# A static schedule of three engines made with other settings: patience, idle holding, two modelled costs

## The diff under test

The host's planning run is made with other settings. The patience, 0.3 us before, is now each of 0.1, 0.15, 0.2 and 0.3 us, with four rounds each (six before) that begin from an even spread of 0.45 us per PE task (0.6 before); the best modelled end of the sixteen rounds gives the lists. The rule by which ACT or DVE was left idle in the plan for a more urgent task that was soon to come is gone. The passes of the first four transposes are modelled with 0.12 us in place of 0.06. A change of kind on PE costs 0.09 us in the model as before, but the passes of N now count as of the same kind as the values' matmuls. Nothing else of the program changes: the same instructions, in other orders on ACT, DVE and PE where the plan comes out otherwise.

```diff
--- before.py
+++ after.py
@@ -26,8 +26,9 @@
 
 STEPS = [(c, p, mt) for c in range(NCH) for p in range(PAIRS) for mt in range(4 * c + 4)]
 NSTEP = len(STEPS)
-AHEAD, PATIENCE = 60, 0.3
-ROUNDS, HOLD = 6, 0.15
+AHEAD = 60
+PATIENCE = (0.1, 0.15, 0.2, 0.3)
+ROUNDS = 4
 EXP_FIXED = 300
 
 
@@ -251,7 +252,7 @@
                   "B": [("BL",) + lab[1:]], "O": [("Z", n // 4 * PAIRS + PAIRS - 1)], "F": [("E", ("T", NT + n)), n == 0 and ("WR", 7)]}[what]
             of += [("dma", "w" + what.lower() + "ab"[(lab[2] // 4 if what in "KQ" else lab[2])])] if (
                 what in "KQ" and n == 0) or (what == "V" and n < 4) else []
-            us = {"T": 0.06, "N": 0.08, "B": 0.14}.get(what, 0.216) * (k1 - k0)
+            us = {"T": 0.12 if what == "T" and n < 4 else 0.06, "N": 0.08, "B": 0.14}.get(what, 0.216) * (k1 - k0)
             task("pe", k, us, *((of + [bank(groups.index(lab))]) if k0 == 0 else []))
             if k1 == PASSES[what]:
                 task("end", ("D", lab), 0.0, k)
@@ -337,15 +338,13 @@
                     stack.pop()
         return late
 
-    def run(late, seen):
-
+    def run(late, patience):
 
         left = {k: len(of) for k, (_, _, of) in tasks.items()}
         ready = {k: 0.0 for k in tasks}
-        could, coming, order = {}, {}, {}
+        could, order = {}, {}
         for e in ("act", "dve"):
             could[e], order[e] = [], []
-            coming[e] = sorted((seen[k], k) for k in tasks if tasks[k][0] in (e, "any") and k in seen)
         begun, pe_at, mode = set(), {}, None
 
         heads = {what: [(i, k) for i, k in enumerate(pe) if k[0] == what][::-1] for what in "SVG"}
@@ -384,7 +383,7 @@
             first = min([q[-1][0] for q in heads.values() if q], default=0)
             for what, q in heads.items():
                 if q and left[q[-1][1]] == 0 and q[-1][0] < first + AHEAD:
-                    wait = PATIENCE if q[-1][0] > first else 0.0
+                    wait = patience if q[-1][0] > first else 0.0
                     starts.append((max(free["pe"] + wait, ready[q[-1][1]]), "pe" + what))
             for engine in could:
                 if could[engine]:
@@ -392,21 +391,15 @@
             t, engine = min(starts)
             if engine[:2] == "pe":
                 k = heads[engine[2]].pop()[1]
-                t += 0.09 if k[0] != mode else 0.0
-                mode, pe_at[k] = k[0], t
+
+                tiling = "V" if k[0] == "G" and k[1][0] == "N" else k[0]
+                t += 0.09 if tiling != mode else 0.0
+                mode, pe_at[k] = tiling, t
                 free["pe"] = t + tasks[k][1]
                 finish(k, free["pe"] + 0.17)
                 continue
             k = min((k for k in could[engine] if ready[k] <= t), key=lambda k: (late[k], ready[k]))
             end = t + length(k, engine)
-            soon = coming[engine]
-            while soon and (soon[0][1] in begun or soon[0][0] <= t):
-                soon.pop(0)
-            hold = [at for at, u in soon[:12] if at < end - HOLD and u not in begun and late[u] < end
-                    and late[u] < late[k]]
-            if hold and late[k] > end + 1.0:
-                free[engine] = hold[0]
-                continue
             for e in could if tasks[k][0] == "any" else [engine]:
                 could[e].remove(k)
             begun.add(k)
@@ -414,13 +407,15 @@
             free[engine] = end
             finish(k, end + 0.12)
         assert len(begun) == sum(e in ("act", "dve", "any") for e, _, _ in tasks.values())
-        return free["pe"], order, pe_at, ready
-
-    best, pe_at, seen = None, {k: 0.6 * i for i, k in enumerate(pe)}, {}
-    for _ in range(ROUNDS):
-        end, order, pe_at, seen = run(latest(pe_at), seen)
-        if best is None or end < best[0]:
-            best = end, order, sorted(pe_at, key=pe_at.get)
+        return free["pe"], order, pe_at
+
+    best = None
+    for patience in PATIENCE:
+        pe_at = {k: 0.45 * i for i, k in enumerate(pe)}
+        for _ in range(ROUNDS):
+            end, order, pe_at = run(latest(pe_at), patience)
+            if best is None or end < best[0]:
+                best = end, order, sorted(pe_at, key=pe_at.get)
     return best[1]["act"], best[1]["dve"], best[2]
 
 
```

## The program it belongs to

```python
def proj(W, b):
    return (x @ W + b).reshape(B, N, H, dk).transpose(0, 2, 1, 3)
Q, K, V = (proj(Wq, bq), proj(Wk, bk), proj(Wv, bv))
scores = jnp.einsum('bhnd,bhmd->bhnm', Q, K) / jnp.sqrt(jnp.float32(dk))
scores = scores + power_law_mask(N, DECAY_SCALE)[None, None]   # causal, -0.25*log(distance)
attn = jax.nn.softmax(scores, axis=-1)
out = jnp.einsum('bhnm,bhmd->bhnd', attn, V)
...
x = x + _L0_attn_ref(_layernorm(x, axis=-1), ...)   # out @ Wo + bo
x = x + _L0_ffn_ref(_layernorm(x, axis=-1), ...)    # complex 512 x 512 product, weights unfolded from G1, G2
```

## Where the time went without the edit

| | before |
|---|---|
| time of three runs, us | 570.32, 572.82, 617.29 (median 572.82) |
| profiled execution, us | 571.32; span of its slowest core 569.8, of the others 564.1 to 568.7 |
| PE busy | 520.0 us (91%), 6144 matmuls |
| DVE busy | 462.0 us (81%), 822 instructions |
| ACT busy | 382.8 us (67%), 526 instructions |
| chain that ended last | PE 63%, DVE 15%, issue 10%, ACT 7%, DMA 4% |
| mean granted TensorE clock | 0.991 to 0.999 |

### One profiled run, no edit

The page is one execution under the profiler, slowest core; times in us unless marked ns, Lnnn a source line. Parts: engine busy times, 40 slices in busy tenths (PEclk is TensorE's granted clock), DMA queues, the critical chain, the costliest instruction groups (busy, mean ns, idle before and its releaser), DMA issues.

```text
span 569.8 us, 16794 instructions; the slowest of 8 cores (564.1 to 569.8 us)
## 1 busy us (share of the span) xinstructions
PE 520.0 (91%) x6144; PEld 249.0 (44%) x6144; DVE 462.0 (81%) x822; ACT 382.8 (67%) x526; POOL 38.3 (7%) x51
## 2 busy tenths in 40 slices
PE   1799989899999999889999998999999999999986
PEld 1334444344544444354444443445445444445443
DVE  5545898999999999987776785887887987888783
ACT  3434767777888878767766775777877787877110
POOL 7000000000000000000000020101111111111020
PEclk9999999999999999999999998999999999999999
DMA  8999231000120100011000079676566465457675
GB/s 196 181 173 240 83 92 59 2 3 1 40 75 3 38 3 3 1 39 39 1 3 2 2 110 151 135 163 148 110 158 163 104 147 136 127 142 165 169 129 168
DMA packets 14175, 52.77 MB, mean 93 GB/s; under 512 B 1744, under 2 KB 1744, under 8 KB 13328
## 3 DMA queue, kind: packets, MB, share of 16 engines
q0 software_dynamic: 7328, 28.05, 27.4%
q1 hardware_dynamic: 6768, 23.65, 12.7%
HBM read 51.69 MB, written 8.39 MB: 105 GB/s over the span
## 4 chain that ended last, share of the span: by engine, by line
PE 63%; DVE 15%; issue 10%; ACT 7%; DMA 4%; DVEq 0%; ACTq 0%; POOLq 0%
PE gp L1045 15%; PE stP L1110 9%; PE gp L1085 9%; PE gp L1095 9%; PE pv L1134 9%; PE gp L1055 7%; ACT PT L984 5%; PE pr L1140 4%; DMA Wo<-wo 4%; DVE PT L847 2%; DVE attnT L864 2%; DVE V L749 2%; PE gp L1032 2%; DVE stat L701 1%; DVE x L774 1%
## 5 line engine op out<-in xcount | busy, mean ns | idle before, releaser
L984 ACT ACTIVATE PT<-stP,negc 128x1024 bf16<-128x1024 f32 (+1 forms) x320 | 301.2, 982 | 85.1 <-PE stP L1112 83.8
L847 DVE TENSOR_TENSOR PT<-PT,decay 128x1024 bf16<-128x1024 bf16 (+1 forms) x320 | 191.4, 605 | 39.8 <-ACT PT L984 37.4
L1134 PE MATMUL pv<-PT,V 128*32 128x256 bf16 (+3 forms) x2560 | 100.6, 260 | 2.8 <-DVE attnT L864 1.6
L1110 PE MATMUL stP<-QT,KT 64*128 64x512 bf16 (+1 forms) x320 | 93.9, 349 | 6.1 <-ACT PT L984 5.6
L1112 PE MATMUL stP<-QT,KT 64*128 64x512 bf16 (+1 forms) x320 | 94.5, 351 | 0.0
L1140 PE MATMUL pr<-PT,ones 128*32 128x256 bf16 (+3 forms) x1280 | 81.2, 259 | 0.0
L1055 PE MATMUL gp<-Wv,xnT 128*128 128x512 bf16 x256 | 66.0, 380 | 9.7 <-DVE V L749 6.2
L1134 PEld LDWEIGHTS pv<-PT,V 128*32 128x32 bf16 x2560 | 58.8, 97 | 34.5 <-issue 31.9
L1045 PE MATMUL gp<-xnT,Wk 128*128 128x512 bf16 x256 | 67.9, 397 | 2.2 <-ACT xnT L956 1.7
L1085 PE MATMUL gp<-Wo,attnT 128*128 128x512 bf16 x256 | 64.1, 385 | 5.9 <-DMA Wo<-wo 2.6
L1095 PE MATMUL gp<-Wf,xn2T 128*128 128x512 bf16 x256 | 63.2, 380 | 2.3 <-DVE outb L783 1.5
(11 more groups left out here) (70 smaller groups left out, 442.1 us busy)
## 6 DMA issues: line engine op xcount, KB each, us to landing
xrot<-x SPq DMA_DIRECT2D x21, 512.0 KB, 3.9
x<-bfn POOLq DMA_DIRECT2D x16, 512.0 KB, 5.9
out<-outb SPq DMA_DIRECT2D x16, 512.0 KB, 4.3
xrot<-bo POOLq DMA_DIRECT2D x12, 512.0 KB, 5.8
xfirst<-x SPq DMA_DIRECT2D x4, 512.0 KB, 6.5
Wk<-wk POOLq DMA_DIRECT2D x2, 1024.0 KB, 21.9
Wq<-wq POOLq DMA_DIRECT2D x2, 1024.0 KB, 26.9
Wv<-wv POOLq DMA_DIRECT2D x2, 1024.0 KB, 34.2
```

What stands on the lines that cost most here:

```text
L847: v.tensor_mul(pt, pt, decay[:, off + no:off + 512].unsqueeze(1).to_broadcast([128, 2, 512 - no])).then_inc(s_pm, 1)
L984: a.activation(p_tile(g, no), st_tile(g, no), AF.Exp, bias=negc[:, c * 8 + p % 2 * 4 + p // 2:][:, 0:1]).then_inc(s_exp, 1)
L1110: t.matmul(stP[g % 2][:, no:512], KT[0:64, ks:ks + 128], QT[0:64, qs + no:qs + 512], start=True, stop=True, tile_position=(0, 0))
L1134: t.matmul(pv[x:x + 32, half * 256 + no // 2:(half + 1) * 256], V[:, vo + h * 64 + half * 32:vo + h * 64 + half * 32 + 32], p_part(g, h, a ...
```

## Expected

The prediction took PE to bound the kernel, busy 445.8 of 470 us between 60 and 530 us, with only idle time to win. It summed 572.8 - 3 - 1 + 1 to about 570 us, range 561 to 579.

## Measured

Run time went down by 0.73%.

The changed kernel takes 568.62 us (median of 20 executions) against 573.19 us before (also 20); the ratio is 0.9927, with a 95% interval of 0.9906 to 0.9948. It is faster by 0.7%. The medians are of all executions; the ratio leaves out the slow ones, one of the changed kernel and two of the kernel before, which took 617 to 641 us.

What follows compares the result with a forecast made beforehand.

Steps and rivals of the forecast that it cites:

- 3 us back between 60 and 250 us: Between 60 and 250 us: 3 us of PE's 13.9 us idle time comes back; DVE's load keeps most of the waits.
- 1 us back later, where PE is short of nothing: In the stretches after 250 us, up to 530 us: 1 us of PE's idle time comes back.
- 1 us lost to more changes of kind, a guess: On PE: lower patience makes it change kind more often, costing 1 us, put as a guess.
- Less idle holding helps DVE's list: DVE's list: without idle holding it has fewer planned gaps, serving PE's idle time between 60 and 250 us a little better.
- The longer modelled transposes change nothing, since the first four wait for the normed input: First four transposes: longer modelled times change nothing, as they wait 15.0 us for normed input from the load and DVE.
- The norms' kind is worth under 1 us either way: The norms' 64 matmuls on PE: counting them as a new kind is worth under 1 us either way.
- A list without holding could cost 12 us: Long DVE tasks ahead of evictions or mask products: PE's 24.2 us idle grows by half, about 585 us; slower, chance 0.06.

## Afterwards

### Why the prediction was right, and where its steps were wrong

The main cause of the 0.7% is the shorter patience: on PE, work that is ready is taken sooner from further ahead, and PE stands idle for less. The several patiences, with the start that came with them, put alone into the kernel before made it faster by 1.1% (ratio 0.9893, interval 0.9859 to 0.9928, which overlaps that of the whole change); a core at full clock took 560.7 us, against 564.1 before and 560.4 with the whole change. With the patience put back to 0.3 us alone, the changed kernel took 565.6 us on such a core and was 0.4% slower than before. ("A core at full clock" is the median span of cores with a mean granted clock of at least 0.999; the slowest core of an execution, which the metric counts, is mostly one with less.)

The forecast was 570 us and no change that matters; 568.62 us was measured, inside its range. It said that PE bounds the kernel and that only its idle time could be given back, less what changes of kind cost. That is how it came out: 8.3 us less idle time and 4.0 us more busy time, between core 7 before and core 0 after, both at nearly full clock (6.6 us less and 4.1 us more between the two cores 7). Term by term:

- *3 us back between 60 and 250 us.* Right: idle time fell from 14.2 to 11.2 us, on both pairs. The reason given, that DVE's load keeps most of the other waits there, was wrong: with a patience of 0.05 us PE's idle time between 150 and 250 us went from 7.5 us before to 2.6 us, while DVE was as busy there (95.1 and 96.6 of 100 us). The waits were a matter of order.
- *1 us back later, where PE is short of nothing.* Too small: idle time between 250 and 530 us fell from 8.4 to 5.3 us, 3.1 us, on the first pair and by 1.5 us on the second. A window that is 96% to 98% busy still held waits of the same kind.
- *1 us lost to more changes of kind, a guess.* Too small: busy time grew by 4.0 us with 41 more changes. Over the kernels with 485 to 568 changes it grew from 516.0 to 522.0 us on cores at nearly full clock, 0.07 us each, where the planning run counts 0.09. The Trainium skill, "TensorEngine Tiling (Array Packing)", under Key Properties, says that a change of tiling mode drains TensorE. The growing busy time agrees with that, though no run here takes the drain apart from other costs of a change of kind.
- *Less idle holding helps DVE's list.* Wrong: that part did nothing. The lists are the same with the rule put back, since in the best round, a first one, it has nothing to look at. This could have been read before any run: the table it looks at begins empty, and the planning run says which round is best.
- *The longer modelled transposes change nothing, since the first four wait for the normed input.* This step failed. The wait is there, but the modelled length decides which engine evicts the third transposes, and that eviction, 1.02 us long, stood on ACT ahead of the short step (a logarithm of the statistics) on which the fourth normed tile waits; that tile's transposes then waited 2.7 us in place of 1.7. The one moved entry alone took a core at full clock from 564.1 to 562.8 us; moved back in the changed kernel, 560.4 became 561.6 us. A cost in a planner acts by the order that it makes, not where it is charged.
- *The norms' kind is worth under 1 us either way.* This held for the plans that the change reaches: 559.9 us without it, 560.4 with it. At a patience of 0.3 us it did not: 562.8 us without it and 565.6 with it, though three small entries of DVE's list differ as well.
- *A list without holding could cost 12 us.* This way was closed from the start: the rule never acted in the round that made the lists before, and with it the changed lists are the same. Nor does the chip depart from the model much: measured less modelled time, at full clock, is 9.7 to 10.9 us for all seven kernels that the planner made.

At the two ends 2.2 us of idle time went that the forecast did not have: 1.1 us by the moved eviction, 0.7 us by the input, which came that much sooner on the one core than on the other (DVE's first work on it begins at 5.53 and 4.86 us), and small pieces. The errors, 2.1 us too little later, 2.2 us not forecast at the two ends and 3.0 us too little lost to changes of kind, partly cancelled: the terms made 3 us of gain, the pair of cores shows 4.3 us. That the size came out right is partly luck.

### What to carry to other kernels

Where a static order is made by a planning run, compare its modelled end with the measured time over a few plans before trusting either; here the offset was 10.3 us within 0.6 us over a spread of 8.6 us, so the model could rank plans that lie some 2 us apart, though not nearer ones (549.9 and 550.2 us modelled took 560.4 and 559.9, 553.2 and 553.1 took 564.1 and 562.8). It pointed at a patience of 0.05 us that the change had not tried and that gave 557.0 us. Test each planner setting by whether the lists differ at all, then on the chip, and not at one value of the others only. Look in a lead-in at which engine carries each small eviction: one of 1 us on ACT, ahead of a 0.3 us step that others wait for, cost 1.2 to 1.3 us at the end of the kernel.

### What the runs showed of the hardware

The slowest core loses by the granted clock, and by waits that others do not have. In the profiled execution of the changed kernel core 3, with a mean clock of 0.990, took 569.2 us where core 0 took 559.9. Two stretches of 10 us show it in its windows, between others at 1.00 (columns: stretch, length, busy time of PE, PEld, DVE, ACT and POOL, granted clock, DMA share, GB/s):

```profile
80.00:90.00 10.00, 9.03 (x86) 4.61 (x83) 7.80 (x15) 5.19 (x11) 0.00 (x0) 0.83 0.17 53
90.00:110.00 20.00, 18.76 (x232) 8.35 (x230) 19.39 (x41) 15.25 (x27) 0.00 (x0) 1.00 0.10 28
110.00:120.00 10.00, 9.01 (x103) 4.07 (x91) 8.27 (x17) 6.07 (x13) 0.00 (x0) 0.83 0.01 2
```

Inside them the clock fell to 0.50, the lower of its two levels (1.2 of 2.4 GHz): from 84 to 86 us it reads 0.50, after 4 us in which PE was busy for 3.0, and PE was busy all the time when it rose again; from 114 to 118 us it reads 0.57, again after 4 us with 3.0 busy. The mean clock alone would account for 1% of the span, 5.7 us; PE was busy for 5.5 us more than on core 0 (525.5 against 520.1). The other 3.8 of the 9.3 us are idle time: the first transposes waited 1.2 us longer in all, the output projection 1.1 us for its weights (core 0: not at all), and one wait of 1.7 us has no known releaser.

The plan has a part in it. The clock fell at the same places on several cores: in both kernels between 80 and 90 and between 110 and 120 us, and near 345 or 350 us, where PE waits for the output weights (2.6 us on core 5 before, 4.6 us on core 6 of the changed kernel, where the clock reads 0.77 from 340 to 350 us). With the patience put back to 0.3 us, it also fell between 155 and 165 us, on five cores, where every core of the other kernels shows 1.00. No run changed a plan to keep the clock up. Over the executions of the changed kernel the slowest core took 567.0 us in the median, 6.6 us more than a core at full clock; before, it was 570.5 against 564.1. Both kernels pay it. The 0.7% of the metric is smaller than the spread from core to core (559.9 to 569.2 us in one execution), and the cores at full clock showed in a few executions what the slowest core needed many for.
